# Attention keys kept per head in 128 rows, with the other head's strip zero

**Profiler page.** The page is one execution under the profiler, slowest core; times in us unless marked ns, Lnnn a source line. Parts: engine busy times, 40 slices in busy tenths (PEclk is TensorE's granted clock), DMA queues, the critical chain, the costliest instruction groups (busy, mean ns, idle before and its releaser), DMA issues. The chain is left out here.

```text
span 2655.3 us, 37362 instructions
## 1 busy us (share of the span) xinstructions
PE 2049.8 (77%) x10384; PEld 1364.3 (51%) x10384; DVE 1437.6 (54%) x4818; ACT 988.3 (37%) x2034; POOL 934.1 (35%) x1306
## 2 busy tenths in 40 slices
PE   6878787868888888879888887969888787757710
PEld 3454544445656564736455464736556464546610
DVE  3564656564646564664656465665656565513322
ACT  3333333324444453435344343434334343223300
POOL 1123323231222222152443425153342516144467
PEclk8677776858878787969787786969688787879965
DMA  4010101021313131242323132142323232255543
GB/s 178 9 38 26 48 17 56 22 76 45 102 35 102 37 102 34 62 134 70 110 72 114 60 104 78 57 133 76 109 65 104 75 97 84 90 161 180 175 124 115
DMA packets 172248, 223.99 MB, mean 84 GB/s; under 512 B 21873, under 2 KB 151425, under 8 KB 170513
## 3 DMA queue, kind: packets, MB, share of 16 engines
q1 hardware_dynamic: 147472, 154.46, 18.6%
q0 software_dynamic: 24576, 67.14, 7.8%
HBM read 129.16 MB, written 100.75 MB: 87 GB/s over the span
## 5 line engine op out<-in xcount | busy, mean ns | idle before, releaser
L908 ACT ACTIVATE probs<-ps_t 128x512 f32<-128x512 f32 (+1 forms) x768 | 393.9, 527 | 803.6 <-PE ps_t L541 792.7
L1132 DVE CUSTOM_DVE_ANT_0 ps_s<-ps_s,mask 128x512 f32<-128x512 f32 (+3 forms) x1024 | 485.7, 513 | 267.4 <-PE ps_s L528 257.6
L528 PE MATMUL ps_s<-KT,QT 48*128 48x256 f32 (+2 forms) x1024 | 441.0, 514 | 157.1 <-DVE mmax L1132 153.3
L541 PE MATMUL ps_t<-QT,KT 64*128 64x256 f32 (+2 forms) x1024 | 440.7, 507 | 26.9 <-DVE QT L1154 13.4
L1638 POOL DMA_INDIRECT sorted_x<-h_tok,place_u x256 | 255.6, 999 | 442.8 <-DVE place_u L1413 371.2
L528 PEld LDWEIGHTS ps_s<-KT,QT 48*128 48x128 f32 x1024 | 240.9, 264 | 319.7 <-DVE mmax L1132 259.3
L591 PE MATMUL ps_m<-w_exp,hT 128*128 x1280 | 347.7, 419 | 49.3 <-ACT hT L898 40.6
L1615 POOL TENSOR_SCALAR_AFFINE_SELECT probs<-probs 128x384 f32<-128x384 f32 x256 | 137.0, 535 | 510.2 <-ACT probs L908 509.2
L591 PEld LDWEIGHTS ps_m<-w_exp,hT 128*128 128x128 f32 x1280 | 253.7, 209 | 107.6 <-issue 74.1
L541 PEld LDWEIGHTS ps_t<-QT,KT 64*128 64x128 f32 x1024 | 228.9, 249 | 141.2 <-DVE QT L1154 56.8
L1654 POOL DMA_INDIRECT yg<-sorted_y,row_y x256 | 247.5, 967 | 92.7 <-issue 57.2
(11 more groups left out here) (169 smaller groups left out, 2873.9 us busy)
## 6 DMA issues: line engine op xcount, KB each, us to landing
xs<-sorted_x SPq DMA_DIRECT2D x320, 128.0 KB, 2.0
sorted_y<-ye SPq DMA_DIRECT2D x160, 256.0 KB, 2.1
x_in<-x SPq DMA_DIRECT2D x16, 512.0 KB, 4.5
x<-x SPq DMA_DIRECT2D x16, 512.0 KB, 4.3
x_dram<-x SPq DMA_DIRECT2D x16, 512.0 KB, 5.4
sorted_x<-zeros SPq DMA_DIRECT2D x64, 128.0 KB
xc<-x_dram SPq DMA_DIRECT2D x64, 128.0 KB
y<-xc SPq DMA_DIRECT2D x64, 128.0 KB, 1.7
```

What stands on the lines that cost most here:

```text
L528: ins = mm(bank[:, at:at + n], QT[r0:r0 + MROW, p, qt * P:(qt + 1) * P], KT[r0:r0 + MROW, p, 0:n], start=True, stop=True)
L541: ins = mm(bank[:, at:at + SEQ - q0], KT[r0:r0 + STRIP, p, kt * P:(kt + 1) * P], QT[r0:r0 + STRIP, p, q0:SEQ], start=True, stop=True)
L908: nc.scalar.activation(probs[:, h % PROB_BUFS, at:at + n], ps_t[:, f % 2, 0:n], ACT.Exp, scale=SCALE)\
L1132: ins = nc.vector.tensor_tensor_reduce(out=ps_s[:, f % 2, at:at + n], in0=ps_s[:, f % 2, at:at + n], in1=mask[:, SEQ - n:SEQ], scale=1.0, ...
```

**Starting point.**

| | before |
|---|---|
| Median of 3 runs | 2653.48 us (2649.73 to 2656.83) |
| Profiled execution, time | 2657.47 us |
| Profiled execution, span | 2655.3 us |
| TensorE busy / weight loads | 2049.8 us (77%) / 1364.3 us (51%) |
| VectorE busy | 1437.6 us (54%) |
| ScalarE busy | 988.3 us (37%) |
| GpSimd busy | 934.1 us (35%) |
| Mean granted TensorE clock | 0.784 |

**Task.**

```python
Q = apply_rope(Q)
K = apply_rope(K)
attn = jnp.einsum('bqhd,bkhd->bhqk', Q, K) * scale
causal = jnp.tril(jnp.ones((S, S), dtype=bool))[None, None]
attn = jnp.where(causal, attn, jnp.asarray(NEG_INF, attn.dtype))
attn = jax.nn.softmax(attn, axis=-1)
out = jnp.einsum('bhqk,bkhd->bqhd', attn, V).reshape(B, S, dim)
...
for e in range(E):
    g = xf @ w_gate[e].T
    u = xf @ w_up[e].T
    y_e = jax.nn.silu(g) * u @ w_down[e].T
    out = out + combine[:, e:e + 1] * y_e
```

**Change tried.** Keys are no longer kept per pair in shared 128 partitions but per head, with 16 blocks in place of 8: a head's strip of 64 partitions holds its keys and the other strip holds zero, cleared once at the start by GpSimd. Both kinds of score products take all 128 partitions of QT (both heads) and of the head's block of KT. The copy of keys out of PSUM becomes two copies of 64 partitions each. TensorE waits for the clearing before its first projections. A small table in one partition is shortened.

```diff
-        KT = sb("KT", [P, PAIRS, SEQ], F32R)
+        KT = sb("KT", [P, HEADS, SEQ], F32R)
...
-        table_i = sb("table_i", [1, 2, 2, P], I32)
+        table_i = sb("table_i", [1, 2, 2, MAX_TILES], I32)
...
-                    r0 = STRIP * (1 - k // 3)
+                    h = 2 * p + 1 - k // 3
...
-                        ins = mm(bank[:, at:at + n], QT[r0:r0 + MROW, p, qt * P:(qt + 1) * P],
-                                 KT[r0:r0 + MROW, p, 0:n], start=True, stop=True)
+                        ins = mm(bank[:, at:at + n], QT[:, p, qt * P:(qt + 1) * P],
+                                 KT[:, h, 0:n], start=True, stop=True)
...
-                    ins = mm(bank[:, at:at + SEQ - q0], KT[r0:r0 + STRIP, p, kt * P:(kt + 1) * P],
-                             QT[r0:r0 + STRIP, p, q0:SEQ], start=True, stop=True)
+                    ins = mm(bank[:, at:at + SEQ - q0], KT[:, h, kt * P:(kt + 1) * P],
+                             QT[:, p, q0:SEQ], start=True, stop=True)
...
             pe.wait_ge(weights_in.sem, 48)
+            pe.wait_ge(setup_p.sem, 7)
...
-                    dst = (QT, KT)[k // 2][:, 4 * (k % 2):4 * (k % 2) + 4, t * P:(t + 1) * P]
-                    copy(dst, ps_t[:, f % 2, :].rearrange("p (j n) -> p j n", j=4)).then_inc(stack_ready.sem, 1)
+                    src = ps_t[:, f % 2, :].rearrange("p (j n) -> p j n", j=4)
+                    at = 4 * (k % 2)
+                    if k < 2:
+                        copy(QT[:, at:at + 4, t * P:(t + 1) * P], src).then_inc(stack_ready.sem, 1)
+                    else:
+                        for i in range(2):
+                            strip = slice(STRIP * i, STRIP * (i + 1))
+                            ins = copy(KT[strip, 2 * at + i:2 * at + 8:2, t * P:(t + 1) * P], src[strip])
+                        ins.then_inc(stack_ready.sem, 1)
...
+            po.memset(KT[:].bitcast(F32), 0.0).then_inc(setup_p.sem, 1)
```

More of the change, by code:

```diff
@@ L63 @@
 DUO_PART = [k for k, n in enumerate(DUOS) for _ in range(n)]
-MAX_ROWS = max(DUOS) * 2 * P
+MAX_TILES = max(DUOS) * 2
+MAX_ROWS = MAX_TILES * P
 TAIL_SLOTS = 8
@@ L538, in fill_t @@
                 bank = ps_t[:, f % 2, :]
-                r0, p = STRIP * (h % 2), h // 2
+                p = h // 2
                 for kt, at, q0 in (((0, 0, 0),), ((3, 2 * P, 2 * P), (1, 0, P)), ((2, 0, 2 * P),))[k]:
-                    ins = mm(bank[:, at:at + SEQ - q0], KT[r0:r0 + STRIP, p, kt * P:(kt + 1) * P],
-                             QT[r0:r0 + STRIP, p, q0:SEQ], start=True, stop=True)
+                    ins = mm(bank[:, at:at + SEQ - q0], KT[:, h, kt * P:(kt + 1) * P],
+                             QT[:, p, q0:SEQ], start=True, stop=True)
                 ins.then_inc(t_filled.sem, 1)
@@ L1467, in table_out @@
                 ve.wait_ge(table_tr.sem, k + 1)
-                ts(table_i[0:1, k % 2, 0, :], ps_o[0:1, 0:P], float(EXPERT_W), None, ALU.mult)
-                ts(table_i[0:1, k % 2, 1, :], ps_o[0:1, P:2 * P], float(P), None, ALU.mult).then_inc(table_ready.sem, 1)
+                ts(table_i[0:1, k % 2, 0, :], ps_o[0:1, 0:MAX_TILES], float(EXPERT_W), None, ALU.mult)
+                ts(table_i[0:1, k % 2, 1, :], ps_o[0:1, P:P + MAX_TILES], float(P), None, ALU.mult).then_inc(table_ready.sem, 1)
             def tail(b):
```

**Effect.** About level: a run takes 0.3% less time than it did.

| | before | after |
|---|---|---|
| Median of 12 runs | 2651.23 us (2647.05 to 2657.01) | 2645.25 us (2640.37 to 2648.95) |
| Ratio to before, 95% interval | | 0.997 (0.9959 to 0.9981) |
| Profiled execution, span | 2655.3 us | 2638.3 us |
| Setup, to the first transposed scores | 61.3 us | 71.3 us |
| Attention of the 16 batches, sum | 1172.7 us | 1102.7 us |

A forecast was written before the change was run, and what follows sets the result against it. Attention was taken as bounded by a chain between TensorE and its consumers, VectorE and ScalarE. Terms of -145 and +45 were summed to about -95 us, giving 2560 us, 8 times in 10 between 2450 and 2690 us.

The forecast's parts named there:

- Products on 128 rows hold the clock higher in attention: In attention, score products on 128 rows were to hold TensorE's granted clock near 0.8.
- The gain in attention, 145 us: In attention, faster score fills (90 to 135 us) and other products (perhaps 30 us) were entered as -145 us.
- 30 us for other products: Value products, mask transposes and expert slots inside attention were to gain perhaps 30 us from the higher clock.
- Room in VectorE's wait: In attention, VectorE's maxima, 485.7 us busy with 267.4 us idle before them, were to leave room for the gain.
- Overlap lost: Two heads' score products no longer run beside each other; the second streams behind, about 0.2 us more at high clock.
- the forecast's way to a slower kernel, 2780 us: Attention's clock stays near 0.5 between value products and lost overlap adds 200 us; chance of slower 0.26.
- The added copies, 40 us on the path: Between batches, 128 further ScalarE key copies, 75 us busy, were to put 40 us on the path.
- The clearing of the keys at the start, 0 to 10 us: In the setup, one clearing of keys was to add 0 to 10 us.

**Why the prediction was wrong.**

The kernel became 0.3% faster, 2651.2 to 2645.3 us, because a gain of 60 to 70 us in attention was nearly paid back by 43.5 us of added copies between the attentions and 10 us in the setup. The forecast was 2560 us.

- **Products on 128 rows hold the clock higher in attention: right.** The mean granted clock there went from 0.662 to 0.775; near 0.8 was forecast. With the strips put back and all else of the change kept, attention was again 1173.3 us at 0.663, and the kernel took 2711 us. It is the rows and not the order: run one behind the other on 64 rows, the products brought the clock down to 0.625. Nor is it the columns: added products that nobody reads brought 0.890 on 128 rows and 0.791 on 64. Nor is it that TensorE changes less often between shapes (503 times in attention before, 198 after): with one product a pair of heads back on 64 rows it changed 438 times, and the kernel took 2648.2 us.
- **The gain in attention, 145 us: this is the step that failed.** It was added up from seven fills of a score bank a pair of heads, each 0.1 to 0.15 us shorter, 90 to 135 us in all, and 30 us for other products. A fill was to fall from about 0.7 us to 0.5 to 0.6 us, which is a product at the low clock becoming one at the high clock. But the low clock of one 10 us stretch (0.50) was not the state of attention: its mean was 0.662 already, and a score fill took 0.62 us on average, not 0.7. It went to 0.53 us, as forecast, so a fill gave 0.09 us. VectorE's wait for score fills fell by 64 us (267.4 to 203.7) where 90 to 135 were forecast, and its wait for the transposed maxima by 15 us (154.5 to 140.0) where value products, mask transposes and expert slots were to bring 30. The mask transposes were counted twice, since they are the seventh fill. The whole of attention gained 60 to 70 us.
- **Room in VectorE's wait: right only in part.** The forecast took VectorE's 267.4 us of waiting as room enough for faster products. VectorE still waits 203.7 us for them. But with its row maxima cut to the last 128 columns of each block, the same change took the kernel from 2569.1 to 2533.6 us, 35 us where it gave 6 with the whole maxima: VectorE's work holds back some 30 us of the gain, a term that the sum put at nothing.
- **Overlap lost: right in kind, and feared too much on the other side.** Two products that started together, on the two strips, now start 0.34 to 0.59 us apart. In the kernel before with the order of the heads swapped, so that neighbours share a strip, the loss of the overlap costs 46 us of attention, part of which is the lower clock; the forecast's way to a slower kernel, 2780 us, priced it at 200 (its own terms, 0.3 us on 6 fills of 128 pairs, make 230). How the net gain divides between clock and overlap isn't settled, since no kernel here lost the one without moving the other.
- **The added copies, 40 us on the path: right.** The stages between grew by 43.5 us; with one of the two copies left out they were back at 1011.6 us (1013.9 before) and the kernel took 2589.5 us. That 40 of their 75 busy us would count was a guess that came out. The 5 us that copies cost in the setup were not in the forecast.
- **The clearing of the keys at the start, 0 to 10 us: right.** The setup is 10 us longer, half of it the clearing, which held a VectorE instruction for 4.22 us that took 0.18 us before, and half the copies.

The forecast's terms, -145 and +45, make -100 us and not the -95 that it used; that is small beside the rest. Much of what the gain lacks lies in the clock: two wide products a pair, issued while TensorE waits for maxima, brought it from 0.775 to 0.890 and attention from 1102.7 to 1039.1 us, and the kernel to 2565 us. With a third and the clearing hidden it took 2558.2 us, 0.963 of before.

**What to carry to other kernels.**

Price a clock change from the mean clock and the mean product of the whole stage, each width by itself, never from its coldest stretch. Before stage sums of two profiled executions are compared, see where each lies among its kernel's runs. Where short products on part of the rows leave TensorE at the low clock, zero rows that fill the array can pay, if all neighbouring products take the same shape and the extra evacuation of the padded operand is off the path. An engine's wait that nothing can shorten is a place for products that only keep the clock up, once the products around it are already wide.

**What the runs showed of the hardware.**

- Products on 128 rows of which half are zeros hold the granted clock up, as above, and added ones that nobody reads do so too. In one attention with all score products on 48 or 64 rows, one behind the other, TensorE was busy 64.34 of 74.40 us at a clock of 0.50; a final stage of 128-row products kept 0.81 at 94.31 of 200 us.
- Alternating 64-row and 128-row products leaves at most 0.07 us of overlap between neighbours: behind 512-column products the next started 0.72 to 0.73 us later at the low clock, and the kernel was 8 to 9% slower than before. Two changes a pair of heads at the mask transposes cost 3 us in all.
- A GpSimd memset in SBUF held a short VectorE scalar operation until it ended (0.18 us became 4.22, and 0.41 became 3.73).
- A ScalarE copy out of PSUM takes 591 ns for 64x512 and 605 ns for 128x512, so halving the partitions saves nothing.
